# A delta layer's triangular solves: two groups of heads solved one after the other, or all six heads in one

## The chip, the cores and the metric

The kernel runs on the 8 cores of one Trainium2 chip, the same program on each; every core works on its own half of one of four sequences and exchanges nothing with the others. The time is the device time of the slowest core, in microseconds (us).

## What is computed

The input x is 4 sequences of 1024 tokens with 128 channels. A gated delta layer with 6 heads comes first, then six layers of local attention and a feed-forward part, which the change leaves alone. The delta layer, cut to its core:

```python
x = x + delta(layernorm(x)); x = x + local_layers(layernorm(x))
def step(S, inp):                                   # one token; S is 128 x 32 per head
    q_t, k_t, v_t, g_t, b_t = inp
    S = S * jnp.exp(g_t)[..., None, None]
    corr = jnp.einsum('bhk,bhkv->bhv', k_t, S)
    u = (v_t - corr) * b_t[..., None]
    S = S + k_t[..., None] * u[:, :, None, :]
    return (S, jnp.einsum('bhk,bhkv->bhv', q_t, S))
S, o = lax.scan(step, S0, (qt, kt, vt, gt, bt))
```

The kernel does not go token by token. For each head and each chunk of 128 tokens it inverts a unit lower-triangular matrix of 128 x 128 (identity plus the weighted products of keys), and then needs one step of the state per chunk.

## The kernel before

**Stages.** `delta_layer` goes through the tokens in steps `t`: t = -1 only loads and normalises, t = 0 and t = 1 do the full work on 512 tokens (4 chunks, NB = 4) each, t = 2 finishes the last output. They are called stage 0 (t = 0) and stage 1 (t = 1) here. Each ends with `nc.all_engine_barrier`. Within one, the order of every engine's work is written out by hand, and semaphores tie the engines together.

**The inversion.** The six heads form two groups of three (HG = 3). Of every triangular matrix the diagonal blocks of 32 x 32 are cut out (`lower_blocks`, into `lb`), written to HBM and read back so that each block lies in one partition: 3 heads x 4 chunks x 4 blocks = 48 partitions a group, `sub_a`. Group 0 uses partitions 0 to 47, group 1 partitions 64 to 111. POOL has filled `sub_t` with identities. On them DVE solves the two 16 x 16 triangles of each block by substitution: `substitute(g, j)`, for j = 0 to 14, is a product into `sub_p` and a subtraction from `sub_t`, so 30 instructions a group. While it solves group 1, DVE also does a query product (`weigh_queries(0)` at j = 5) and transposes group 0's loaded inverse (`turn_loaded(0)` at j = 14). SP stores the inverse of a group to HBM (`inverse<-sub_t`) when `solved` says so and loads it back in the layout of tokens, `tc`.

**The joins.** Inverses of 16 become those of 32, 64 and 128 (TO_32, TO_64, TO_128) by two products a level. `first_products` (PART) is a product of a block of `at` with a known inverse; DVE takes it out of PSUM into `p1`, scaled; `second_products` (JOINED) multiplies that by the other inverse; DVE takes it in `join_32`, `join_64` or `join_128`. At the end `whole_w` (WHOLE_W) multiplies the whole inverse `tt` by the keys `kb`. The constant JOIN_ORDER says in which order PE and DVE go through these, `OUTPUT_AFTER` and `NORM_AFTER` behind which of them PE puts the pieces of the previous stage's output (`sums_o`, `output`, `mean_1`, `variance_1`) and of the next stage's layer norm (`turn_x`, `mean_x`, `variance`). DVE has its parts of these (`gated_o`, `residual`, `centre_1`, `centre`) behind the same entries. ACT spreads the joined blocks into `th` and `tt` (`spread_upper`, `spread_diagonal`), group 0, then `take_x` or `inverse_o`, then group 1.

**Lines.** In the profile the solve is L1294 and L1297, `turn_loaded` L1339, the takes of PART L1365, `join_32` L1318 and L1320, the negated copies of `join_64` and `join_128` L1300, `weigh_queries` L1273. On PE, PART is L638 (32), L646 (64), L655 (128), JOINED L675 (32), L681 and L686 (64), L693 (128), `whole_w` L664, `turn_x` L431. On POOL L1039 scales the queries, and L1102 and L1105 scale the keys once `solved` allows it. A float32 matmul appears as two records in the trace and as one in a listing of the program.

## Time and profile before

| | us |
|---|---|
| time, median of 3 runs (914.25 to 915.56) | 914.87 |
| the profiled execution, its own time | 917.21 |
| its span, core 0, the slowest | 915.3 |
| spans of the other cores | 901.5 to 911.5 |
| busy: PE, weight loads, DVE, ACT, POOL | 808.0, 580.7, 679.9, 569.6, 428.5 |
| delta layer, until the local layers begin | about the first 320 of the span |

The profile is one execution, taken on each core; times on a timeline count from the span's start. A row of a timeline gives the start, the time until the end of the last instruction merged into it, the engine, the line, the operation, what it writes and reads, the shape, the number of instructions, and in square brackets how long the engine had been idle and what ended that. "issue" there means that the engine waited for nothing that the profile shows. PEclk is the granted clock of TensorE as a share of 2.4 GHz. The local layers take two thirds of the span with PE busy throughout; the change lies in the delta layer alone.

### The profile page before, as it was taken

To read this page: it belongs to the slowest core of one execution; us is meant where nothing else is said; L and a number is where in the kernel's file an instruction comes from. 1 tells how busy PE (TensorE), PEld (TensorE's weight loads), DVE (VectorE), ACT (ScalarE), POOL (GpSimd) and SP (SyncE) were. 2 spreads that over 40 slices of the span, in tenths; PEclk is the share of its full clock that TensorE was granted. 3 is DMA by queue.
4 is the path that set the end of the run, shared out by engine and by line. 5 is a ranking of instruction groups with operands and counts; after the bars stand their busy time and mean duration, and the time that the engine had idled before them with its cause. 6 is when DMAs were issued, how large, how long until landed. Compare 5 with 4: busy or idle time off the path is not lost. (4 is left out here: it accounts for less than half of the span.)

```text
span 915.3 us, 23628 instructions; the slowest of 8 cores (901.5 to 915.3 us)
## 1 busy us (share of the span) xinstructions
PE 808.0 (88%) x8913; PEld 580.7 (63%) x8913; DVE 679.9 (74%) x1304; ACT 569.6 (62%) x1192; POOL 428.5 (47%) x476
## 2 busy tenths in 40 slices
PE   4496598798498859999999999999999999999984
PEld 2295583485486415676777777767677767777763
DVE  1767635869762379888888888888888888888753
ACT  2746335547342336776778777867777777777763
POOL 2781504876500058554555465545555555455400
PEclk9767577869657569999999999999999999999996
DMA  3002100001102141235223522352235222222210
GB/s 93 1 1 49 23 2 1 1 1 35 37 1 93 62 143 47 70 84 158 51 65 88 154 57 67 71 171 51 64 72 170 58 65 57 66 53 61 62 43 15
DMA packets 57168, 56.37 MB, mean 62 GB/s; under 512 B 22880, under 2 KB 55392, under 8 KB 56288
## 3 DMA queue, kind: packets, MB, share of 16 engines
q1 hardware_dynamic: 57056, 54.86, 22.6%
q8 instruction: 72, 1.18, 0.6%
q14 instruction: 40, 0.33, 0.1%
HBM read 21.10 MB, written 1.90 MB: 25 GB/s over the span
## 5 line engine op out<-in xcount | busy, mean ns | idle before, releaser
L1809 POOL TENSOR_TENSOR turn<-prod 128x512 f32<-128x512 f32 x120 | 152.8, 1273 | 231.5 <-DVE prod L1866 231.3
L1866 DVE TENSOR_TENSOR prod<-banks,tabs 128x1024 f32<-128x1024 f32 x120 | 146.2, 1220 | 26.2 <-PE banks L1552 25.8
L1818 POOL TENSOR_TENSOR turn<-turn,rs 128x512 f32<-128x512 f32 x120 | 122.6, 1043 | 6.9 <-ACT rs L1721 6.9
L1552 PE MATMUL banks<-w2s,y 128*128 128x512 f32 x240 | 122.9, 593 | 0.0
L1883 DVE TENSOR_REDUCE ss<-sq 128x8 f32<-128x512 f32 x120 | 81.6, 683 | 2.8
L1570 PEld LDWEIGHTS banks<-msk,turn 128*128 128x128 f32 x480 | 55.5, 140 | 43.1 <-issue 42.3
L1697 ACT ACTIVATE sq<-banks 128x512 f32<-128x512 f32 x120 | 69.6, 580 | 12.7 <-DVE prod L1866 12.6
L1615 PEld LDWEIGHTS banks<-v,pt 128*32 128x32 f32 x1920 | 49.7, 108 | 43.1 <-ACT ot L1754 22.0
L1570 PE MATMUL banks<-msk,turn 128*128 128x128 f32 x480 | 74.0, 277 | 3.4 <-ACT ot L1754 2.1
L1552 PE MATMUL banks<-act_room,y 128*128 128x512 f32 x120 | 65.9, 639 | 9.8 <-ACT sq L1697 6.4
L1249 DVE SCALAR_TENSOR_TENSOR room<-room,cw 128x512 f32<-128x512 f32 (+1 forms) x84 | 60.7, 787 | 12.2 <-issue 7.1
L1740 ACT ACTIVATE qt<-banks 128x512 f32<-128x512 f32 x60 | 35.9, 598 | 50.9 <-PE banks L1570 50.9
L1615 PE MATMUL banks<-v,pt 128*32 128x130 f32 x1920 | 66.1, 277 | 0.0
L1594 PE MATMUL banks<-kx,qt 128*32 128x128 f32 x1920 | 64.9, 276 | 0.0
L1594 PEld LDWEIGHTS banks<-kx,qt 128*32 128x32 f32 x1920 | 48.8, 109 | 18.9 <-issue 18.9
L1898 DVE COPY kx<-banks 64x512 f32<-64x512 f32 x60 | 41.7, 694 | 13.1 <-PE banks L1570 12.1
L1732 ACT ACTIVATE kx<-banks 64x512 f32<-64x512 f32 x60 | 35.2, 586 | 24.9 <-PE banks L1570 24.9
L1904 DVE TENSOR_REDUCE mx<-banks 128x8 f32<-128x512 f32 x60 | 41.2, 687 | 8.3 <-PE banks L1594 5.7
L1747 ACT ACTIVATE pt<-banks 128x512 f32<-128x512 f32 x60 | 35.8, 597 | 14.2 <-PE banks L1603 14.1
L1635 PE MATMUL banks<-ot,w2s 128*128 128x128 f32 x320 | 42.6, 276 | 1.5 <-ACT ot L1754 1.5
L1917 DVE TENSOR_TENSOR att<-banks,rc 128x512 f32<-128x512 f32 x60 | 41.5, 692 | 2.1
L1908 DVE TENSOR_TENSOR e<-banks,mx 128x512 f32<-128x512 f32 x60 | 41.5, 692 | 2.1
(231 smaller groups left out, 1793.8 us busy)
## 6 DMA issues: line engine op xcount, KB each, us to landing
v<-v_tok SPq DMA_DIRECT2D x360, 65.0 KB, 2.0
w2s<-in_weights SPq DMA_DIRECT2D x4, 2713.5 KB, 13.2
v<-v_tok SPq DMA_DIRECT2D x236, 32.5 KB, 1.9
act_room<-in_weights SPq DMA_DIRECT2D x1, 2713.5 KB, 12.4
act_room<-in_weights SPq DMA_DIRECT2D x1, 2048.0 KB, 9.5
w1s<-in_w SPq DMA_DIRECT2D x1, 966.0 KB, 7.5
lower<-room SPq DMA_DIRECT2D x12, 64.0 KB, 1.8
sub_a<-lower SPq DMA_DIRECT2D x4, 192.0 KB, 2.9
```

The source lines that it names most:

```text
L1249: ins = v.scalar_tensor_tensor(dst, pre[0:m, n % PRE, s.start + tap:tap + C], cw[0:m, n, tap:tap + 1], dst, ALU.mult, ALU.add)
L1552: pe.matmul(a_bank(n), shifted(y, t), w[t // MT % WSLOTS][:, at:at + 512], start=True, stop=True).then_inc(proj_done, 1)
L1570: last = pe.transpose(turn_bank[:, i * P:(i + 1) * P], src[:, i * P:(i + 1) * P], ident)
L1594: last = pe.matmul(sc[n * WIN:(n + 1) * WIN, i * P:(i + 1) * P], qt[:, j, n * WIN:(n + 1) * WIN], keys, start=False, stop=True, skip_group ...
L1615: last = pe.matmul(pv[n * WIN:(n + 1) * WIN, i // 2, i % 2 * 2:i % 2 * 2 + 2, :], pt[:, s % 2, i, n * WIN:(n + 1) * WIN], v2[:, h, n, :, i ...
L1635: last = pe.matmul(out_bank, w[t // MT % WSLOTS][:, at:at + P], ot[:, s % 3, i, :], start=(h == 0 and i == 0), stop=(h == 1 and i == UP - 1))
L1697: a.activation(sq[:, r % 2, :, :].rearrange("p h d -> p (h d)"), a_bank(3 * s + kind), ACT.Square)\
L1809: gp.tensor_tensor(turn[:, r % ROTS, :, :].rearrange(halves, s=2), prod[:, r % 2, 0, :, :].rearrange(halves, s=2), prod[:, r % 2, 1, :, :] ...
L1818: gp.tensor_tensor(turn[:, r % ROTS, :, :], turn[:, r % ROTS, :, :], along(rs[:, s % 2, kind, :], DH), ALU.mult).then_inc(rot_done, 1)
L1866: v.tensor_tensor(prod[:, r % 2, :, :, :], a_bank(n).rearrange("p (h d) -> p h d", h=HU).unsqueeze(1) .to_broadcast([P, 2, HU, DH]), tabs[ ...
L1883: v.tensor_reduce(ss[:, s % 2, kind, :], sq[:, r % 2, :, :], AX.X, ALU.add).then_inc(red_done, 1)
L1898: v.tensor_copy(kx[HI, s % 2 * UP:(s % 2 + 1) * UP, 1, at:at + NW, :], turn_bank[HI, :].rearrange("p (i n k) -> p i n k", i=UP, n=NW))\
```

## The change

The two solves become one. `substitute(j)` works on partitions 0 to 111 at once, on the same number of elements in each; the 16 partitions between the groups hold zeros (`sub_a`, set once by POOL at t = -1) and identities. DVE waits for both groups' blocks, does `weigh_queries(0)` in the solve and the other five behind it, and then transposes group 0's inverse. SP waits for one `solved`, issues both stores, and then waits for and issues the loads in turn. JOIN_ORDER alternates between the groups at each level, and the pieces of layer norm and output have other places.

```diff
-JOIN_ORDER = ((PART, TO_32, 0), (JOINED, TO_32, 0), (PART, TO_64, 0), (PART, TO_32, 1), (JOINED, TO_64, 0),
-              (JOINED, TO_32, 1), (PART, TO_128, 0), (PART, TO_64, 1), (JOINED, TO_128, 0), (JOINED, TO_64, 1),
-              (WHOLE_W, TO_128, 0), (PART, TO_128, 1), (JOINED, TO_128, 1), (WHOLE_W, TO_128, 1))
+JOIN_ORDER = ((PART, TO_32, 0), (PART, TO_32, 1), (JOINED, TO_32, 0), (JOINED, TO_32, 1), (PART, TO_64, 0),
+              (PART, TO_64, 1), (JOINED, TO_64, 0), (JOINED, TO_64, 1), (PART, TO_128, 0), (PART, TO_128, 1),
+              (JOINED, TO_128, 0), (WHOLE_W, TO_128, 0), (JOINED, TO_128, 1), (WHOLE_W, TO_128, 1))
...
-OUTPUT_AFTER = ((JOINED, TO_64, 0), (JOINED, TO_32, 1), (PART, TO_128, 0), (JOINED, TO_128, 0))
-
-NORM_AFTER = ((JOINED, TO_64, 0), (PART, TO_128, 0), (JOINED, TO_128, 0))
+OUTPUT_AFTER = ((JOINED, TO_32, 1), (PART, TO_64, 1), (JOINED, TO_64, 1), (PART, TO_128, 1))
+
+NORM_AFTER = ((JOINED, TO_32, 1), (JOINED, TO_64, 0), (PART, TO_128, 0))
...
                         for g, heads in enumerate(groups):
-                            sp.wait_ge(solved, g + 1)
+                            if g == 0:
+                                sp.wait_ge(solved, 1)
                             sp.dma_start(scratch_t[g].rearrange(by_block, k=NBL), whole_of(sub_t[g]))\
                                 .then_inc(t_stored[g], 16)
+                        for g, heads in enumerate(groups):
                             sp.wait_ge(t_stored[g], 16)
...
+                            g.memset(room_a_s[:], 0.0).then_inc(zeros_set, 1)
+                            g.wait_ge(zeros_set, 2)
...
-                    for n, sub in enumerate(sub_t):
-                        g.memset(whole_of(sub), 0.0).then_inc(eye_ready, 1)
-                        g.wait_ge(eye_ready, 2 * n + 1)
-                        g.memset(whole_of(sub)[:, 0:BL * BL:BL + 1], 1.0).then_inc(eye_ready, 1)
-                        g.wait_ge(eye_ready, 2 * n + 2)
+                    eyes = whole_of(room_t_s[both])
+                    g.memset(eyes, 0.0).then_inc(eye_ready, 1)
+                    g.wait_ge(eye_ready, 1)
+                    g.memset(eyes[:, 0:BL * BL:BL + 1], 1.0).then_inc(eye_ready, 1)
+                    g.wait_ge(eye_ready, 2)
...
-                    for g, heads in enumerate(groups):
+                    for g in range(len(groups)):
                         v.wait_ge(a_loaded[g], 16)
-                        v.wait_ge(eye_ready, 2 * g + 2)
-                        for j in range(HALF - 1):
-                            if g and j == 5:
-                                weigh_queries(0)
-                            if g and j == 14:
-                                turn_loaded(g - 1)
-                            ins = substitute(g, j)
-                            if j + 2 < HALF:
-                                link(ins)
-                        ins.then_inc(solved, 1)
-
-                    weighed_after = {(JOINED, TO_32, 0): range(1, 4), (PART, TO_32, 1): range(4, H1)}
+                    v.wait_ge(eye_ready, 2)
+                    for j in range(HALF - 1):
+                        if j == 5:
+                            weigh_queries(0)
+                        ins = substitute(j)
+                        if j + 2 < HALF:
+                            link(ins)
+                    ins.then_inc(solved, 1)
+                    for h in range(1, H1):
+                        weigh_queries(h)
+                    turn_loaded(0)
+
```

The order of PE's work at the start of the block products of stage 0, before:

```order
38 L638 MATMUL banks<-tc,at 32x16 x48
39 L675 MATMUL banks<-tc,room 32x16 x48
40 L646 MATMUL banks<-tc,at 32x32 x24
41 L638 MATMUL banks<-tc,at 32x16 x48
42 L681 MATMUL banks<-room,tc 32x32 x4
```

PE's order at the same place with the change (L642 is the former L638, L679 the former L675, L650 the former L646, L435 is `turn_x`):

```order
38 L642 MATMUL banks<-tc,at 32x16 x96
39 L679 MATMUL banks<-tc,room 32x16 x96
40 L435 MATMUL banks<-msk,xin 128x128 x4
41 L650 MATMUL banks<-tc,at 32x32 x48
42 L685 MATMUL banks<-room,tc 32x32 x4
```

All 192 matmuls of the 32 level now stand in one row; before, 24 matmuls of the 64 level and, further down, `turn_x` stood among them.

DVE's order around the end of the solve of stage 0, before:

```order
107 L1339 STREAM_TRANSPOSE tc<-tc 128x128 x3
108 L1294 TENSOR_TENSOR sub_p<-sub_a,sub_t 48x30
109 L1297 TENSOR_TENSOR sub_t<-sub_t,sub_p 48x2x15
110 L1365 TENSOR_TENSOR room<-banks,t 128x4x16 x3
111 L1318 TENSOR_TENSOR tc<-tc,banks 128x4x16
```

And with the change:

```order
77 L1300 TENSOR_TENSOR sub_p<-sub_a,sub_t 112x30
78 L1303 TENSOR_TENSOR sub_t<-sub_t,sub_p 112x2x15
79 L1279 TENSOR_TENSOR pm<-pm,banks 128x128 x5
80 L1345 STREAM_TRANSPOSE tc<-tc 128x128 x3
81 L1371 TENSOR_TENSOR room<-banks,t 128x4x16 x3
82 L1345 STREAM_TRANSPOSE tc<-tc 128x128 x3
```

The transposes of group 0's inverse moved from inside the last solve to behind it and behind five query products; group 1's follow the takes of group 0's first products.

## Rows read from the trace of the kernel before

**Rows 1.** DVE timeline, stage 0: transposes after the inverse's trip.
```profile
103.96 0.70 DVE L1339 STREAM_TRANSPOSE tc<-tc 128x128 f32<-128x128 f32 x3 [2.44 <-DMA tc<-inverse]
```

**Rows 2.** DVE and POOL timelines, stage 1: the solves and what lies beside them.
```profile
214.80 0.19 DVE L1294 TENSOR_TENSOR sub_p<-sub_a,sub_t 48x30 f32<-48x30 f32 x1
...
221.72 1.36 DVE L1297 TENSOR_TENSOR sub_t<-sub_t,sub_p 48x126 f32<-48x126 f32 x1
...
229.47 0.20 DVE L1294 TENSOR_TENSOR sub_p<-sub_a,sub_t 48x30 f32<-48x30 f32 x1
...
239.28 0.19 DVE L1297 TENSOR_TENSOR sub_t<-sub_t,sub_p 48x30 f32<-48x30 f32 x1
...
242.15 1.84 DVE L1273 TENSOR_TENSOR pm<-pm,banks 128x512 f32<-128x512 f32 x3
...
218.88 8.10 POOL L1039 TENSOR_TENSOR act_room<-act_room,rs 128x512 f32<-128x512 f32 x6 [4.70 <-ACT rs L959]
```

**Rows 3.** SP timeline: loads of blocks, stores and loads of the inverse.
```profile
79.27 0.32 SPq L412 DMA_DIRECT2D sub_a<-lower  x1
86.78 0.32 SPq L416 DMA_DIRECT2D inverse<-sub_t  x1
89.26 0.38 SPq L419 DMA_DIRECT2D tc<-inverse  x1
96.40 0.30 SPq L416 DMA_DIRECT2D inverse<-sub_t  x1
...
216.73 0.32 SPq L412 DMA_DIRECT2D sub_a<-lower  x1
```

**Rows 4.** DMA issues of 195 to 260: size, median us to landing.
```profile
sub_a<-lower SPq DMA_DIRECT2D x2, 192.0 KB, 2.9
...
tc<-inverse SPq DMA_DIRECT2D x2, 192.0 KB, 2.8
```

**Rows 5.** PE timeline, block products of stage 0.
```profile
95.69 1.48 PE L638 MATMUL banks<-tc,at 32*32 32x16 f32 x96 [6.71 <-DVE tc L1339]
...
100.09 1.11 PE L646 MATMUL banks<-tc,at 32*32 32x32 f32 x33 [1.17 <-issue]
104.42 1.47 PE L638 MATMUL banks<-tc,at 32*32 32x16 f32 x94 [3.22 <-DVE tc L1339]
107.93 0.18 PE L638 MATMUL banks<-tc,at 32*32 32x16 f32 x1 [2.04 <-issue]
...
116.92 1.49 PE L646 MATMUL banks<-tc,at 32*32 32x32 f32 x48
118.34 2.82 PE L693 MATMUL banks<-tt,room 64*64 64x64 f32 x24
...
124.88 4.26 PE L664 MATMUL banks<-tt,kb 128*128 128x128 f32 x24
129.07 1.43 PE L655 MATMUL banks<-wt,at 64*64 64x64 f32 x21
...
131.83 2.94 PE L664 MATMUL banks<-tt,kb 128*128 128x128 f32 x24
```

**Rows 6.** PE timeline, block products of stage 1.
```profile
243.75 0.95 PE L646 MATMUL banks<-tc,at 32*32 32x32 f32 x27 [1.55 <-issue]
...
250.19 0.21 PE L681 MATMUL banks<-room,tc 32*32 32x32 f32 x1 [1.62 <-issue]
...
266.53 5.08 PE L664 MATMUL banks<-tt,kb 128*128 128x128 f32 x24
...
274.30 2.94 PE L664 MATMUL banks<-tt,kb 128*128 128x128 f32 x24
```

**Rows 7.** PE timeline of core 4, stage 0.
```profile
105.44 0.18 PE L638 MATMUL banks<-tc,at 32*32 32x16 f32 x1 [1.77 <-issue]
...
109.42 0.83 PE L675 MATMUL banks<-tc,room 32*32 32x16 f32 x46 [0.22 <-issue]
```

**Rows 8.** Windows, stage 0: busy us of PE, PEld, DVE, ACT, POOL, then PEclk.
```profile
126.00:128.00 2.00, 2.00 (x13) 2.00 (x13) 0.69 (x3) 0.60 (x1) 0.00 (x0) 0.58 0.00 0
```

More of the change, by code:

```diff
@@ L265, in delta_layer @@
         groups = [range(h, h + HG) for h in range(0, H1, HG)]
-        sub_a, sub_t, sub_p = [[room_s[g * P // 2:g * P // 2 + BLOCKS] for g in range(len(groups))]
-                               for room_s in (sb("sub_a", [P, 2 * HALF_STEP]), sb("sub_t", [P, 2 * HALF_STEP]),
-                                              sb("sub_p", [P, 2 * (HALF // 2) ** 2]))]
+        both = slice(0, P // 2 + BLOCKS)
+        room_a_s, room_t_s = sb("sub_a", [P, 2 * HALF_STEP]), sb("sub_t", [P, 2 * HALF_STEP])
+        room_p_s = sb("sub_p", [P, 2 * (HALF // 2) ** 2])
+        sub_a, sub_t = [[room_s[g * P // 2:g * P // 2 + BLOCKS] for g in range(len(groups))]
+                        for room_s in (room_a_s, room_t_s)]
         def halves_of(sub):
@@ L1099, in _ @@
                     g.wait_ge(kt_ready, H1)
-                    g.wait_ge(solved, len(groups))
+                    g.wait_ge(solved, 1)
                     for h in range(H1):
@@ L1286, in lower_blocks, with substitute @@
                         v.tensor_tensor(lb[:, h, :, :], lb[:, h, :, :], beta_rows(h, BL), ALU.mult).then_inc(lb_ready, 1)
-                    def substitute(g, j):
+                    def substitute(j):
                         below = HALF - 1 - j
-                        part = sub_p[g][:, 0:2 * below * (j + 1)].rearrange("p (q i n) -> p q i n", q=2, i=below)
-                        shape = [BLOCKS, 2, below, j + 1]
-                        a_half, t_half = halves_of(sub_a[g]), halves_of(sub_t[g])
+                        part = room_p_s[both, 0:2 * below * (j + 1)].rearrange("p (q i n) -> p q i n", q=2, i=below)
+                        shape = [both.stop, 2, below, j + 1]
+                        a_half, t_half = halves_of(room_a_s[both]), halves_of(room_t_s[both])
                         link(v.tensor_tensor(part, a_half[:, :, j + 1:HALF, j:j + 1].to_broadcast(shape),
@@ L1369, in _ @@
                                 (join_32, join_64, join_128)[i](h)
-                        for h in weighed_after.get((kind, i, g), ()):
-                            weigh_queries(h)
                         if (kind, i, g) == (JOINED, TO_32, 1):
```

## The prediction

> **What bounds the kernel now.** I read four views in this order: the DVE timeline around the solve, the SP timeline with the DMA issues, the PE timeline of the block products, and the granted clock. They show a chain with three links in each of the two stages, called stage 0 (70 to 140 us) and stage 1 (205 to 285 us). Every stage ends at a barrier of all engines, so what ends a stage later ends the run later; nothing after it makes up for it. All cores run the same program.
>
> Link one is DVE. It solves group 0, then group 1: the second solve of stage 0 runs from the store of the first at 86.78 to its own store at 96.40, that of stage 1 from 229.47 to the store at about 239.5 [rows 1 to 3]. Link two is the trip through HBM: store the inverse, load it back as `tc`. In stage 0 it ends with the transposes at 103.96, 7.6 us after the solve [rows 1]. Link three is PE with the products: from the end of its last stop it runs without a wait worth naming until the last `whole_w` begins, 107.93 to 131.83 (23.9 us) and 250.19 to 274.30 (24.1 us) [rows 5, 6]. That start of the last `whole_w` is my mark; what follows it does not change.
>
> Two details of link three decide the sum. The first is the stops marked "issue", where PE waits for no semaphore and no engine: in stage 0 one that ends at 100.09, with 15 of 48 records of the first 64-level product behind it, and one of 2.04 us that ends at 107.93 before the last two records of the second 32-level product [rows 5]. Between them lie 33 + 94 = 127 records. In stage 1 they end at 243.75 and 250.19, and 27 + 96 + 4 = 127 records lie between [rows 6]. So PE stops at fixed places of its own instruction stream, 127 records apart, and not at an event elsewhere. I read this as the supply of instructions: blocks of 127 records (weight load and matmul each), of which the next comes no sooner than some 4 us after the one before has begun. Core 4 gives the 4 us: its stop ends at 105.44, and 128 records on, at 109.42, it hesitates again for 0.22 us [rows 7]. The second detail is the clock. In this phase PE is granted 1.2 GHz; it rises to 2.4 at about 127.5 in stage 0 [rows 8], and in stage 1 behind the first `whole_w`, which takes 5.08 us where the second takes 2.94 [rows 6]; in both that is some 20 us after the second stop ended.
>
> **What the change does to link one.** One solve of 30 instructions replaces two. It works on 112 partitions in place of 48, on as many elements in each. I price it as a group alone: the second solve took 9.6 us in stage 0 and 10.0 in stage 1, each with one query product in it, which stays, and with the transposes of `tc` (0.70 us), which go out [rows 1, 3]; 8.9 and 9.3 us remain. It must now wait for both groups' blocks. The load of the second was issued at 79.27 and 216.73, and takes 2.9 us to land [rows 3, 4]: the solve starts at 82.2 and 219.6, where in stage 1 group 0's began at 214.8. What POOL does over its start in stage 0 is small (query products on a quarter of the columns); I add 0.3, an estimate. It ends at 82.2 + 8.9 + 0.3 = **91.4, against 96.4**.
>
> In stage 1 POOL scales the queries from 218.88 for 8.10 us, six products of 1.35 us [rows 2]. The DVE instructions of the solve under them take 1.36 us in place of 0.28 (row 221.72): one DVE instruction gets through for each of POOL's. The first solve took 14.7 us; one without a query product (0.6) is worth 8.7, so the collisions cost 6.0 [rows 2]. The single solve starts 0.7 us into this stretch, so five such collisions are left, of about 1.1 us: 5.5, or 3.5 if two short instructions fit between two of POOL's, since the first ones are the shortest. I take 5.1. It ends at 219.6 + 9.3 + 5.1 = **234.0, against 239.5** (range 232 to 235).
>
> **Link two.** SP now issues both stores, then waits and issues both loads. Store 0 was seen 2.5 us after its issue (86.78 to 89.26) [rows 3]; a load of `tc` takes 2.8 to land [rows 4]. With the second store in the same queues behind it: 2.5 + 2.8 + 0.7 = 6.0 (bounds 5.3 and the 7.6 measured for group 1). So the first transposes, T0, come at **97.4** and **240.0**. The second group's load lands a microsecond later, and DVE has group 0's products to take first, so it costs nothing. The five query products now stand ahead of the transposes: 1.84 us for three on 512 columns [rows 2], 3.1 for five, inside these 6 us; without that cover they would cost 3.1. From here on PE has nothing to do until T0: before, it did group 0's first levels while group 1's inverse was under way.
>
> **Link three.** After T0 PE must do what it did after its second stop (23.9 and 24.1), and what it did before that: 32-level products of group 0, both kinds, its first 64-level product, and group 1's first 32-level product. Three of these step on by 1.3 us and one by 1.45 [rows 5]: 5.35. PE starts 0.45 after T0 (103.96 to 104.42) [rows 1, 5], and waits an estimated 0.9 between group 0's and group 1's first product, since DVE takes group 0's results before it transposes group 1: 1.35. Group 1's first 128-level product now lies ahead of the clock's rise; it took 1.43 fast and costs 2.82 slow [rows 5]: 1.4. Without stops: 23.9 + 5.35 + 1.35 + 1.4 = 32.0, and 32.2 in stage 1.
>
> Now the stops. All four 32-level products stand in one row, 384 records at 15 ns (1.48 us for 96). Boundaries keep their places: the first some 80 records into the phase, at T0 + 1.7. The next block comes 4 us on, at T0 + 5.6, and PE reaches its end at T0 + 4.4: a stop of 1.2. The following block is all 32-level products, 2.0 us of work against 3.9 of supply: 1.9. The third holds the rest of them, the turn of x or the first sum, and 64-level products at 31 ns (1.49 us for 48): 3.2 of work, a stop of 0.7. In stage 1 the fourth holds the output product and the joins of the 64 level, an estimated 2.9: a stop of 1.0; in stage 0 the 2 us average of x covers it. Sum: 3.8 and 4.8. From T0 to the mark: 35.8 and 37.0.
>
> The Trainium skill speaks of this too. Its page "Runtime: NRT & Kernel Launch", section "Instruction fetch mechanics", says that instructions come in 16 KiB blocks of 256, and that crossing a block's boundary is mostly hidden. The block's size agrees with the 127 pairs of records; that crossing is hidden does not agree with the 2.04 us row. By that rule the sum would be without the stops, which is the second rival.
>
> In stage 1 the change also adds a wait on DVE: `gated_o` now stands after the 32-level joins and needs ACT, which first spreads group 0's blocks. I estimate it at T0 + 13.4 to 14.7; behind it wait the takes of the 64-level products. PE finishes these at T0 + 15.5 because of its stops, so it is covered, and would cost up to 2 us without them. The store of zeros on POOL at the start of a stage is one pair in place of two, and its new zeros for `sub_a` lie under the first loads; nobody waits for either: nothing.
>
> **Sum.** Stage 0: 97.4 + 35.8 = 133.2 against 131.8: +1.4. Stage 1: 240.0 + 37.0 = 277.0 against 274.3: +2.7. Together **+4.1 us**. The profiled execution took 917.21 (span 915.3) and would take 921.3; on the median of 914.87 this is **919.0**. DVE is spared 5 us of solving a stage; it comes back as PE work that is no longer done under the second solve and its trip.
>
> **The rivals.**
> (a) *The clock rises sooner.* In my sum it rises 20 us after the third stop, at T0 + 34. If it rises 20 us after the second, as before, that is T0 + 30: the second half of a 128-level join and a `whole_w` at 2.94 in place of 4.26 or 5.08 [rows 5, 6], 2.0 and 2.9 us less: 914.1, no change. For it: that the second stop was the last sizeable one before says nothing of what a third would do. Against: nothing of its size stood in those 20 us.
> (b) *No stops.* If the blocks are there by the time PE has idled before T0, the 8.6 us of stops are gone: 910.4, and lower still with an early clock, faster than before. Against it: before, PE had idled 6 us ahead of 95.69 just so, and stopped after 207 records all the same [rows 5].
> (c) *The clock rises too late*, after the last `whole_w`, if the stops of the 64 level put it off: 5.08 in place of 2.94, twice: +4.3, and the last products slower too: 924. It decides from a rise later than T0 + 37.
>
> **How the numbers follow.** The forecast has 0.65, with a range of its own of 916 to 922 (T0 a microsecond either way in each stage, stops between 2.5 and 5.6 us each). (a) has 0.15, (b) 0.08, (c) 0.12. The range leaves out (b) and the upper half of (c): 913.5 to 924.5. This kernel's measurement can tell 0.2%, 1.8 us, from no change. Slower by more than that: most of the forecast and (c), 0.72; the same: (a) and the forecast's edge, 0.17; faster: (b) and the luckiest part of (a), 0.11.
>
> **What would show it.** The solve's end near 91.4 and 234; the first transposes of `tc` at 97.4 and 240; three stops marked "issue" in stage 0 and four in stage 1, 127 records apart; the last `whole_w` at 133 and 277. The prediction is wrong if these stops are missing or under half as long, if the granted clock rises before T0 + 30, or if an instruction on 112 partitions takes longer than one on 48.

## The result, and the profile after

| | before | after |
|---|---|---|
| time, median of 6 runs each, side by side (us) | 914.54 (913.65 to 915.56) | 918.23 (917.57 to 919.83) |
| ratio after to before, 95% interval | | 1.0043 (1.003 to 1.0055) |
| the profiled execution, its own time | 917.21 | 917.57 |
| its longest span | 915.3 (core 0) | 915.8 (core 6) |

The kernel became slower by 3.7 us by the medians and by 3.9 by the ratio (2.7 to 5.0), where 4.1 had been forecast. The two profiled executions differ by 0.36 us only; the timed runs carry the verdict, and the traces tell where the time lies.

The DVE timeline after, stage 0, core 6 (start, length, engine, line, operation, output and inputs, shapes, count, idle time before it and what ended it):

```profile
82.86 0.20 DVE L1300 TENSOR_TENSOR sub_p<-sub_a,sub_t 112x30 f32<-112x30 f32 x1 [4.81 <-DMA sub_a<-lower]
...
91.90 0.19 DVE L1303 TENSOR_TENSOR sub_t<-sub_t,sub_p 112x30 f32<-112x30 f32 x1
92.01 1.07 DVE L1279 TENSOR_TENSOR pm<-pm,banks 128x128 f32<-128x128 f32 x5
97.93 0.70 DVE L1345 STREAM_TRANSPOSE tc<-tc 128x128 f32<-128x128 f32 x3 [4.85 <-DMA tc<-inverse]
```

The one solve starts at 82.86 and ends at 92.09, and an instruction on 112 partitions takes what one on 48 took (0.19 us for 30 elements in both, [rows 2]). The transposes of group 0's inverse come 5.84 us later; of those DVE is idle 4.85. At 103.96 [rows 1] it was group 1's inverse that was turned. Counted from the last product of the lower blocks on DVE, as a mean of the eight cores, the second inverse to be turned comes 3.4 and 3.3 us sooner than before (22.1 in place of 25.5 in stage 0, 27.5 in place of 30.8 in stage 1), but the first comes about 2 us later (19.9 in place of 17.8, 25.3 in place of 23.4). The SP timeline after, same place, shows the trip between them:

```profile
92.12 0.78 SPq L419 DMA_DIRECT2D inverse<-sub_t  x2
94.74 1.12 SPq L423 DMA_DIRECT2D tc<-inverse  x2
```

Both stores go out together, and both loads 2.62 us later, which answers to the 2.5 us of one store before [rows 3]. The second store costs next to nothing.

The POOL and DVE timelines after, stage 1:

```profile
218.14 8.07 POOL L1045 TENSOR_TENSOR act_room<-act_room,rs 128x512 f32<-128x512 f32 x6 [4.70 <-ACT rs L963]
...
219.20 0.26 DVE L1300 TENSOR_TENSOR sub_p<-sub_a,sub_t 112x30 f32<-112x30 f32 x1 [5.06 <-DMA sub_a<-lower]
...
219.74 1.15 DVE L1300 TENSOR_TENSOR sub_p<-sub_a,sub_t 112x56 f32<-112x56 f32 x1
...
221.18 1.19 DVE L1300 TENSOR_TENSOR sub_p<-sub_a,sub_t 112x78 f32<-112x78 f32 x1
222.40 1.28 DVE L1303 TENSOR_TENSOR sub_t<-sub_t,sub_p 112x78 f32<-112x78 f32 x1
223.71 1.38 DVE L1300 TENSOR_TENSOR sub_p<-sub_a,sub_t 112x96 f32<-112x96 f32 x1
225.13 1.21 DVE L1303 TENSOR_TENSOR sub_t<-sub_t,sub_p 112x96 f32<-112x96 f32 x1
...
233.40 3.07 DVE L1279 TENSOR_TENSOR pm<-pm,banks 128x512 f32<-128x512 f32 x5
239.81 0.70 DVE L1345 STREAM_TRANSPOSE tc<-tc 128x128 f32<-128x128 f32 x3 [3.34 <-DMA tc<-inverse]
```

Five instructions of over 1.1 us stand in the solve, all under POOL's scaling of the queries (218.14 to 226.21); the same forms take 0.2 to 0.3 us later in the solve. The solve lasts 14.3 us against 9.2 in stage 0.

The PE timeline after, stage 0, from the first product behind the trip to the last weight product, the mark:

```profile
98.39 1.48 PE L642 MATMUL banks<-tc,at 32*32 32x16 f32 x96 [8.81 <-DVE tc L1345]
100.52 1.48 PE L642 MATMUL banks<-tc,at 32*32 32x16 f32 x96 [0.65 <-DVE tc L1345]
101.79 0.41 PE L679 MATMUL banks<-tc,room 32*32 32x16 f32 x14
102.50 1.91 PE L679 MATMUL banks<-tc,room 32*32 32x16 f32 x128 [0.30 <-issue]
106.23 0.88 PE L679 MATMUL banks<-tc,room 32*32 32x16 f32 x50 [1.82 <-issue]
107.04 1.11 PE L435 MATMUL banks<-msk,xin 128*128 128x128 f32 x4
108.08 2.61 PE L650 MATMUL banks<-tc,at 32*32 32x32 f32 x90
...
120.78 2.50 PE L659 MATMUL banks<-wt,at 64*64 64x64 f32 x21
...
125.73 4.12 PE L668 MATMUL banks<-tt,kb 128*128 128x128 f32 x24
...
131.31 2.94 PE L668 MATMUL banks<-tt,kb 128*128 128x128 f32 x24
```

and of stage 1:

```profile
244.66 1.91 PE L679 MATMUL banks<-tc,room 32*32 32x16 f32 x128 [0.48 <-issue]
248.11 0.82 PE L679 MATMUL banks<-tc,room 32*32 32x16 f32 x44 [1.55 <-issue]
...
253.42 1.52 PE L458 MATMUL banks<-ot,wo1s 128*128 128x128 f32 x4 [0.45 <-DVE ot L1140]
...
267.62 4.82 PE L668 MATMUL banks<-tt,kb 128*128 128x128 f32 x24
...
273.91 2.27 PE L668 MATMUL banks<-tt,kb 128*128 128x128 f32 x18
```

The reader should see three things. PE is idle 8.81 us before the first product; before, it had been idle 6.71 there and then did group 0's first levels ([rows 5]: 95.69 to about 101) while group 1's inverse was under way. There are two stops marked "issue" in each stage, 128 records apart, of 0.30 and 1.82 and of 0.48 and 1.55 us; the third and fourth that were forecast are missing, on all eight cores. And the mark of this core stands at 131.31 and 273.91, 2 and 3 us ahead of the forecast, where core 0 of before had 131.83 and 274.30 [rows 5, 6].

Windows after give the clock's rise (window, its length, busy us and instructions of PE, PEld, DVE, ACT, POOL, then PEclk, DMA share, GB/s):

```profile
126.00:128.00 2.00, 2.00 (x10) 2.00 (x11) 0.25 (x1) 0.10 (x1) 0.00 (x0) 0.50 0.00 0
128.00:130.00 2.00, 2.00 (x19) 1.88 (x18) 0.00 (x0) 1.21 (x3) 0.00 (x0) 0.94 0.01 4
...
270.00:272.00 2.00, 2.00 (x13) 2.00 (x13) 0.00 (x0) 0.95 (x2) 0.00 (x0) 0.60 0.00 0
```

A mean of 0.94 in two microseconds that began at 0.5 puts the rise 0.24 us into them, at 128.2; a mean of 0.60 puts it at 271.6. That is 22.0 and 23.5 us behind the starts of PE's work after the second stop; before it had been 19.8 (107.93 to 127.7, [rows 5, 8]).

One core of one execution is a poor measure here, since its place differs from core to core. So I used another for the comparison of kernels: on each core, the time from the end of the last product of the lower blocks on DVE (which does not depend on the solve) to the start of the last weight product, as a mean over the eight cores of the profiled execution; single cores differ in it by up to 3 us. It is given as "lower blocks to mark". For before it is 53.9 us in stage 0 and 58.5 in stage 1, for after 54.2 and 59.8: 1.6 us more in all. A second profiled execution of the kernel after (below) gives 55.3 and 60.1, 3.1 more. So the measure is good to about 1.5 us in the sum. It leaves out what follows: from the last weight product of stage 1 to the span's end the cores of before took 628.5 to 641.1 us and those of after 630.6 to 641.9 (means 636.2 and 636.7; 638.6 in the second execution of after). The time is that of the slowest core, so it holds a part that the measure does not see.

### The profile page after: what moved, and what is told of

It reads as the page before. It is cut to its first block and busy times, and to the rows that moved or that the text cites. A ratio compares the mean times of both kernels' runs of the same rounds, so it can differ in the third digit from the quotient of the medians.

```text
span 915.8 us, 23561 instructions; the slowest of 8 cores (907.0 to 915.8 us)
## 1 busy us (share of the span) xinstructions
PE 810.7 (89%) x8913; PEld 583.6 (64%) x8913; DVE 662.5 (72%) x1244; ACT 569.2 (62%) x1192; POOL 427.5 (47%) x473
## 5 line engine op out<-in xcount | busy, mean ns | idle before, releaser
L1751 ACT ACTIVATE pt<-banks 128x512 f32<-128x512 f32 x60 | 35.8, 597 | 13.8 <-PE banks L1607 13.8
```

## The experiments

All ratios are to the kernel before, run on the same chip in turn. "Timed" is the ratio less one times the median of before there.

| kernel | lower blocks to mark, stage 0, stage 1 (us) | ratio (95%) | timed (us) |
|---|---|---|---|
| before | 53.9, 58.5 | 1 | 0 |
| after | 54.2, 59.8 | 1.0043 (1.003 to 1.0055) | +3.9 |
| e7, after again | 55.3, 60.1 | 1.0038 (1.0008 to 1.0068) | +3.5 |
| e1, one solve, old order | 54.6, 59.5 | 1.0018 (1.0008 to 1.0027) | +1.6 |
| e2, two solves, new order | 56.8, 62.8 | 1.0076 (1.0057 to 1.0094) | +7.0 |
| e3, after, PE kept busy | 54.2, 59.6 | 1.0032 (1.0021 to 1.0044) | +2.9 |
| e4, before, PE kept busy | 53.1, 58.2 | 0.9989 (0.998 to 0.9998) | -1.0 |
| e5, no scaling | 55.0, 58.4 | 0.9986 (0.9948 to 1.0024) | -1.3 |
| e9, e5 and weighing behind | 53.7, 54.5 | 0.9953 (0.9927 to 0.9978) | -4.3 |
| e6, work in the gap | 50.7, 63.9 | 1.0029 (1.0002 to 1.0057) | +2.7 |
| e8, e6 with one wait mended | 51.4, 59.3 | 0.9982 (0.9962 to 1.0001) | -1.6 |
| e10, e8 and scaling behind the solve | 50.6, 56.2 | 0.9957 (0.9936 to 0.9978) | -3.9 |
| e11, e10 and gating later | 50.8, 54.9 | 0.9884 (0.9838 to 0.993) | -10.6 |

### e1 and e2: each half of the change alone

e1 is the kernel after with the three tables of before. e2 is the kernel before with the three tables of after (and the weighings of queries 1 to 3 behind the first 32-level products, which the new order needs).

```diff
 e1, from the kernel after:
-JOIN_ORDER = ((PART, TO_32, 0), (PART, TO_32, 1), (JOINED, TO_32, 0), (JOINED, TO_32, 1), (PART, TO_64, 0),
+JOIN_ORDER = ((PART, TO_32, 0), (JOINED, TO_32, 0), (PART, TO_64, 0), (PART, TO_32, 1), (JOINED, TO_64, 0),
...
 e2, from the kernel before:
-JOIN_ORDER = ((PART, TO_32, 0), (JOINED, TO_32, 0), (PART, TO_64, 0), (PART, TO_32, 1), (JOINED, TO_64, 0),
+JOIN_ORDER = ((PART, TO_32, 0), (PART, TO_32, 1), (JOINED, TO_32, 0), (JOINED, TO_32, 1), (PART, TO_64, 0),
...
-                    weighed_after = {(JOINED, TO_32, 0): range(1, 4), (PART, TO_32, 1): range(4, H1)}
+                    weighed_after = {(PART, TO_32, 0): range(1, 4), (PART, TO_32, 1): range(4, H1)}
```

> The changed kernel with JOIN_ORDER, OUTPUT_AFTER and NORM_AFTER of the kernel before: the single solve alone. Theory A (what costs is that no product can be done before the one trip of the inverse is over, so all of them lie behind it; their order among themselves hardly matters): first transposes of the inverse as in the changed kernel, the last whole_w 34 us later give or take 1, time within 2 us of the changed kernel's 918.2. Theory B (the dense row of 32-level products, with its stops, is what costs): the old order spreads them, saves 2 to 3 us a stage, time 912 to 914, not above before.

> The kernel before with the changed JOIN_ORDER, OUTPUT_AFTER and NORM_AFTER, two solves kept; the query products 1 to 3 on DVE move one entry forward (behind the first 32-level product of group 0), or PE and DVE would wait for each other. Theory A: PE stands at group 1's first product until the second trip is over, so everything but one product of 1.3 us lies behind it, and that trip ends 6 us later than the single solve's: last whole_w some 4 to 5 us a stage later than before, time 922 to 926. Theory B (only the merged solve costs, the order gains by overlap): time 910 to 914.

Measured: e1 1.0018 (1.0008 to 1.0027), e2 1.0076 (1.0057 to 1.0094). The new order with two solves costs 7 us, and e2's PE timeline of stage 0, core 0, shows where:

```profile
95.43 1.48 PE L638 MATMUL banks<-tc,at 32*32 32x16 f32 x96 [7.39 <-DVE tc L1339]
103.32 1.48 PE L638 MATMUL banks<-tc,at 32*32 32x16 f32 x96 [6.41 <-DVE tc L1339]
```

After the first product PE is idle for 6.41 us, because group 1's product now stands ahead of all that group 0 could do under group 1's solve and trip. With one solve that cover is gone anyway. The time forecast for e2, 922 to 926, was met (922.68); its mark came 2.9 and 4.4 us later, where 4 to 5 were forecast. The solve alone (e1) costs 1.6 us, with a median of 916.06: theory A had the mark 34 us behind the first transposes, give or take 1 (34.6 and 33.8 as means of the cores), which came, and a time within 2 us of 918.2, which it misses by 0.1; theory B, 912 to 914 and not above before, fell. From e1 to the whole change is another 2.3 us by the times (3.9 less 1.6), while the lower blocks to the mark show nothing (54.6 and 59.5 against 54.2 and 59.8). The interval of e1 ends at 1.0027 where that of after begins at 1.003, but e7's (1.0008 to 1.0068) holds most of e1's. So a price of the order by itself, once there is one solve, is likely and not shown.

### e3 and e4: is it PE's idleness?

Both put written matmuls of 128x512, with their result unused, into PE's idle ahead of the first product. e3 is the kernel after with seven, e4 the kernel before with five.

```diff
                     pe.wait_ge(kt_ready, H1)
+                    for _ in range(7):
+                        pe.matmul(join_banks[0], ident, msk[:, 0:4, :].rearrange("p m n -> p (m n)"), start=True, stop=True)
                     pe.wait_ge(pm_ready, 1)
```

> The changed kernel with seven float32 matmuls of 128x512 on constants put in front of the block products on PE, in the stretch of 6 to 8 us in which PE is idle; their result is overwritten. Theory A (TensorE's lower clock in this phase is worth as much as the change cost; it fell because PE was idle during solve and trip): granted clock 1.0 from the first product on, 128-level products 1.4 in place of 2.8 us, whole_w 2.9 in place of 4.8, last whole_w 5 to 7 us a stage sooner, time 904 to 909, below the kernel before. Rival: the products hang on DVE's takes and on the instruction supply, not on the array's clock: under 2 us a stage, 914 to 918.

> The kernel before with five such matmuls in the same place, where PE idles 6 us ahead of the first product. Its later gaps (2 to 3 us for the second inverse, and the stop of 2 us) stay. Theory A: the clock stays high through group 0's products, and falls again or not in the later gaps: 2 to 6 us a stage, time 903 to 911. Rival (clock not what binds): 912 to 915.

Measured: e3 1.0032, e4 0.9989; the first lies within the interval of the kernel after, the second is a gain of 1.0 us. So the clock theory's 904 to 909 and 903 to 911 fell, and the rivals' 914 to 918 and 912 to 915 held (medians 917.82 and 913.69). The PE timeline of e3, stage 0, core 5:

```profile
88.18 6.28 PE L755 MATMUL banks<-msk 128*128 128x512 f32 x14 [0.69 <-ACT wt L922]
96.96 1.01 PE L642 MATMUL banks<-tc,at 32*32 32x16 f32 x96 [2.50 <-DVE tc L1347]
98.64 1.32 PE L642 MATMUL banks<-tc,at 32*32 32x16 f32 x96 [0.67 <-DVE tc L1347]
101.17 1.90 PE L679 MATMUL banks<-tc,room 32*32 32x16 f32 x128 [1.21 <-issue]
104.90 1.05 PE L679 MATMUL banks<-tc,room 32*32 32x16 f32 x64 [1.83 <-issue]
```

and stage 1:

```profile
243.64 0.94 PE L642 MATMUL banks<-tc,at 32*32 32x16 f32 x88 [0.67 <-DVE tc L1347]
245.45 0.22 PE L642 MATMUL banks<-tc,at 32*32 32x16 f32 x5 [0.86 <-issue]
...
249.18 1.16 PE L679 MATMUL banks<-tc,room 32*32 32x16 f32 x72 [1.95 <-issue]
```

This settles what the stops are tied to. Seven written matmuls are 14 records, and the stop of stage 0, which had come behind 14 records of the second kind, now comes ahead of all of them: 14 sooner. In stage 1 it comes behind 96 + 88 = 184 records in place of 96 + 96 + 20 = 212: 28 sooner, since stage 0's 14 count as well. The stops keep their place in PE's instruction stream, 128 records apart, and shift with what is written ahead of them. From the end of one to the end of the next are 3.73 us in e3 (101.17 to 104.90, 245.45 to 249.18) and 3.73 and 3.45 after; I had taken 4; over all cores and both executions of the kernel after it is 3.45 to 4.01.

The clock answers too. The first product is fast (1.01 us against 1.48), the second already slower on the way (1.32), and the windows of e3 on the same core give 0.73 from 98 to 100 and 0.50 from 100 on:

```profile
98.00:100.00 2.00, 1.32 (x96) 1.25 (x97) 1.28 (x6) 0.00 (x0) 2.00 (x3) 0.73 0.04 8
100.00:102.00 2.00, 0.83 (x63) 0.82 (x64) 0.37 (x2) 0.00 (x0) 2.00 (x3) 0.50 0.00 0
...
128.00:130.00 2.00, 2.00 (x12) 1.88 (x12) 0.00 (x0) 0.64 (x2) 0.00 (x0) 0.59 0.00 0
```

Work ahead of the trip held the 2.4 GHz for one more product; it fell to 1.2 in the small products all the same and came back as late as ever (PEclk is 0.59 from 128 to 130). So the idle stretch is lost as time, and filling it with something useless gives nothing back that the times can show in e3, and 1.0 us in e4. In e4 the ten records put ahead moved the stops too: their sum from the first transposes to the mark is 1.8 and 2.2 us as a mean of the cores, where before had 3.4 in both stages, so that gain can't be put down to the clock. What the change would cost if the clock stayed high throughout these products, no run shows: in e3 it fell all the same.

### e5 and e9: what the collisions with POOL cost

e5 is the kernel after with POOL scaling one column of each query in place of 512; it leaves the scaling of the queries out, so its output is not that of the layer. e9, which leaves it out too, also moves the weighing that stands inside the solve behind it.

```diff
-                        g.tensor_tensor(q, q, rs[:, n % 2, s], ALU.mult).then_inc(q_ready, 1)
+                        g.tensor_tensor(q[:, 0:1], q[:, 0:1], rs[:, n % 2, s][:, 0:1], ALU.mult).then_inc(q_ready, 1)
...
 e9 only:
-                        if j == 5:
-                            weigh_queries(0)
...
-                    for h in range(1, H1):
+                    for h in range(H1):
                         weigh_queries(h)
```

> The kernel after, with POOL's scaling of the queries in stage 1 (L1045, 8.07 us x6 in the profile after) done on one column in place of 512, so the queries are left unscaled. Theory: the long instructions of DVE in the solve of stage 1 (1.15 to 1.38 us in place of 0.2 to 0.3, and the weighing of 3.07 in place of 1.07) come from POOL working at the same time. Then the solve of stage 1 falls from 14.3 to about 9.3 us and the last weight product of stage 1 starts about 5 us earlier, counted from the end of the lower blocks; stage 0, whose solve has no scaling beside it, changes by less than 0.3. Time: about 913 (918.2 - 5). Rival: the solve's end is set by something else, or the stage waits for another thing once it is short; then the time stays within 1.5 us of 918.

> The kernel e5 (the queries scaled on one column only, so left unscaled) with the one weighing that stands inside the solve on DVE moved behind it. Theory: in e5 POOL no longer held DVE up, but that weighing waited 3.35 us for PE's products inside the solve. With it behind, the solve of stage 1 takes 8.9 to 9.3 us as in stage 0 (14.3 in the kernel after, 12.6 in e5), the first transposes come 5 us sooner after the lower blocks, and so does the last weight product: 55 against 59.8 to 60.1; time about 5 us under the kernel after, 913. Rival: PE's query products and key turns end so late that the block products wait for them, and the last weight product gains less than 2.5 us on e5's 58.4.

Measured: in e5 the long instructions are gone, and still the solve of stage 1 takes 13.0 us (mean of eight cores; 14.4 and 14.8 in the two executions of after). The DVE timeline of e5, core 7, stage 1, shows the wait that had been hidden:

```profile
227.54 0.69 DVE L1279 TENSOR_TENSOR pm<-pm,banks 128x512 f32<-128x512 f32 x1 [3.35 <-PE banks L618]
```

`weigh_queries(0)` waits 3.35 us inside the solve for PE's query product (3.35 to 4.71 on the eight cores). So in the trace the 5 us expected of stage 1 did not come: it gains 1.4 to 1.7, as the rival, another wait behind the first, would have it. The time does not decide: its ratio of 0.9986 is 4.8 us under e7's on the same chip, near the 5 us forecast, but its interval is 3.5 us to either side and overlaps e7's. With that wait moved as well, e9's solve takes 8.6 us, stage 1 goes from 59.8 and 60.1 to 54.5 (55 was forecast), and the time is 0.9953 of before (0.9927 to 0.9978), 8 us less than the kernel after by the two ratios. The collisions and the weighing inside the solve are together worth 5.3 to 5.6 us of stage 1; the collisions alone 1.4 to 1.7 of them. The weighing alone was not tried. That the time fell by 8 where the trace has 6 to 7 in both stages is within the intervals.

### e6 and e8: useful work in the gap

If filling the gap with idle work gives nothing, moving real work there should. e6 has the next norm's turn and mean (stage 0) and the gated output's sums (stage 1) on PE ahead of the first product, and what follows them between earlier levels; ACT and DVE take their parts accordingly. In e8 one of them, stage 1's variance, stands later again.

```diff
-OUTPUT_AFTER = ((JOINED, TO_32, 1), (PART, TO_64, 1), (JOINED, TO_64, 1), (PART, TO_128, 1))
+OUTPUT_AFTER = ((PART, TO_32, 1), (JOINED, TO_32, 0), (JOINED, TO_32, 1), (PART, TO_64, 1))      e6
+OUTPUT_AFTER = ((PART, TO_32, 1), (JOINED, TO_32, 0), (JOINED, TO_32, 1), (JOINED, TO_64, 1))    e8
...
-NORM_AFTER = ((JOINED, TO_32, 1), (JOINED, TO_64, 0), (PART, TO_128, 0))
+NORM_AFTER = ((JOINED, TO_32, 1), (PART, TO_32, 0), (PART, TO_32, 1))
...
+                    if ahead:
+                        turn_x()
+                        mean_x()
+                    if behind:
+                        sums_o(0)
                     for kind, i, g in JOIN_ORDER:
...
                     if behind:
                         squares_o(0)
+                        inverse_o(0)
+                    if ahead:
+                        take_x()
+                        square(1, every)
```

> The kernel after, with work that PE does between the levels of block products moved into PE's idle 6 us between the end of the solve and the return of its result: the turning and the mean of the next layer's norm in stage 0, the sums of the gated output in stage 1; the rest of that work stands between other levels, earlier than in the kernel after. Theory: the 6 us of the trip through DRAM are empty on PE, and what is put there is taken off the stretch from the first transposes to the last weight product: about 3 us in stage 0 and 2 to 3 in stage 1. Time: about 912.5, below the kernel before. Rival one: the moved operations wait for ACT or DVE, which are behind in that stretch, and hold up the first transposes: no gain, 918. Rival two: the empty 6 us are filled but the products then run longer at the low clock or the stops come at other places: gain under 1.5 us, 917.

> The kernel after itself, unchanged, as the control for the two others on the same chip: 918.2 us, 1.0043 of the kernel before, with the interval of 1.003 to 1.0055 narrowed. If it comes out near 1.002, the order of the levels (which stood at 1.0018 with the old order) has no price of its own; if it stays above 1.003, it has one of about 2 us.

> The kernel e6 with one operation of stage 1 moved back: the variance of the finished tokens stands behind the second group's 64-level joins, not ahead of them. Theory: in e6 stage 0 gained 3.5 us or more, counted from the end of the lower blocks to the last weight product (50.7 against 54.2), but stage 1 lost 3.7, because PE waited 5.84 us at that variance for squares that ACT had queued behind its spreads. Without that wait stage 1 comes out at the kernel after's 59.8 to 60.1 or up to 2 less, and the time falls by 3.5 to 5.5 from the kernel after's: 913 to 915, at or just below the kernel before. Rival: the wait only moves to the second group's joins, which need the same spreads; stage 1 then stays 2 us or more above the kernel after and the time at 916.5 to 918.

Measured: e7, the control, 1.0038. e6 gained in stage 0 what was expected (50.7 against 54.2 and 55.3) and lost it in stage 1 (63.9 against 59.8 and 60.1), so the time forecast, below the kernel before, did not come. Its PE timeline, stage 0 and then stage 1, core 7:

```profile
92.28 1.08 PE L435 MATMUL banks<-msk,xin 128*128 128x128 f32 x4 [5.04 <-DVE pm L1285]
94.05 2.08 PE L440 MATMUL banks<-xt,msk 128*128 128x512 f32 x2 [0.69 <-ACT xt L797]
98.27 1.48 PE L642 MATMUL banks<-tc,at 32*32 32x16 f32 x96 [2.15 <-DVE tc L1351]
...
258.02 0.79 PE L444 MATMUL banks<-lsq,msk 128*128 128x128 f32 x2 [5.84 <-ACT lsq L786]
```

In stage 0 two operations of 3.2 us stand in the gap and the first product waits no longer than for its data. In stage 1 PE waits 5.84 us for squares that ACT could only do behind its spreads, which its own timeline shows without a break to 257.8:

```profile
246.28 1.93 ACT L913 ACTIVATE wt<-tc 32x128 f32<-32x128 f32 x6 [9.84 <-DVE tc L1332]
...
253.93 3.84 ACT L920 ACTIVATE tt<-tc 32x128 f32<-32x128 f32 x12
```

Neither of the rivals on record had this wait; they looked at the first transposes. With it moved (e8), stage 1 is back at 59.3 and the time at 0.9982 (0.9962 to 1.0001): at the kernel before or a little under it, and with a median of 913.38 where 913 to 915 was forecast.

### e10 and e11: a version that beats both

e10 takes e8 and lets POOL scale stage 1's queries behind the solve. ACT writes the norms into the queries' squares, so that it need not wait for POOL; the key turns and the gated output's sums stand ahead of the query products; products 4 and 5 with their weighings stand between the first two block products. e11 puts the gating and its followers one place later.

```diff
+                    if behind:
+                        g.wait_ge(solved, 1)
                     for n in range(H1):
                         normalise_queries(n)
...
                         if (kind, i, g) == (PART, TO_32, 1):
+                            if behind:
+                                pe.wait_ge(ostd_ready, 2)
+                            for h in range(late, H1):
+                                query_products(h)
                             pe.wait_ge(pm_ready, 4)
...
 e11, from e10:
-OUTPUT_AFTER = ((PART, TO_32, 1), (JOINED, TO_32, 0), (JOINED, TO_32, 1), (JOINED, TO_64, 1))
+OUTPUT_AFTER = ((JOINED, TO_32, 0), (JOINED, TO_32, 1), (PART, TO_64, 1), (PART, TO_128, 0))
```

> The kernel e8, and in stage 1 POOL scales the queries behind the solve in place of during it; with it the key turns stand on PE ahead of the query products, two of the six query products and their weighings stand between the first block products, and the norms are written into the keys' square buffer, so that ACT need not wait for POOL. Nothing is left out. Theory: the solve of stage 1 takes 9 us (14.3 in the kernel after), and PE does query products in the idle of the trip; about 2 us of query products come into the stretch behind the first transposes, so stage 1 gains 3 to 4 on e8 and the time is 910 to 912, below the kernel before. Rival: POOL's scaling and the keys' weighting end so late, or hold up DVE's takes, that the first weight product waits: gain on e8 under 1 us.

> The kernel e10 with the four operations of the gated output in stage 1 one place later each on DVE and PE: gating behind the first group's 32-level joins, output behind the second group's, mean behind the second group's 64-level products, variance behind the first group's 128-level products. Theory: in e10 the gating's 4.1 us on DVE (237.5 to 241.4, each instruction about 1 us beside POOL's keys) stand ahead of the joins whose results ACT's 11.5 us of spreads wait for, so all behind them is late by it. With it behind, the spreads start 2 to 4 us sooner, stage 1 falls from 56.2 to about 53.5 and the time by 2 to 3: 908 to 909.5, ratio 0.993 to the kernel before. Rival: the output's product then makes PE wait in a place where ACT's spreads hid it in e10, or the second group's joins are what the spreads wait for: gain under 0.7.

Measured: e10 0.9957 (0.9936 to 0.9978), 3.9 us under the kernel before, with a median of 911.30 where 910 to 912 was forecast; e11 0.9884 (0.9838 to 0.993), where 0.993 was forecast. The solve of stage 1 takes 8.6 us in both, as in e9, with all the work done. The POOL, PE and DVE timelines of e10, core 0, show where the scaling went and what it meets there:

```profile
225.66 7.39 POOL L1070 TENSOR_TENSOR act_room<-act_room,kd 128x512 f32<-128x512 f32 x6 [14.49 <-DVE sub_t L1331]
```

```profile
227.07 5.77 PE L618 MATMUL banks<-act_room 128*128 128x128 f32 x32 [2.30 <-POOL act_room L1070]
233.11 1.01 PE L642 MATMUL banks<-tc,at 32*32 32x16 f32 x96 [0.27 <-DVE tc L1373]
234.05 2.23 PE L618 MATMUL banks<-act_room 128*128 128x128 f32 x16
```

```profile
238.39 1.02 DVE L1168 SCALAR_TENSOR_TENSOR ot<-ot,nw,sg 128x128 f32<-128x128 f32 x1
239.33 1.13 DVE L1167 TENSOR_TENSOR ot<-ot,u0t 64x128 f32<-64x128 f32 x1
```

PE's query products fill the trip, and the first block product starts 0.27 us behind them, at 2.4 GHz (1.01 us; PEclk is 1.00 from 233 to 240). The gating, 0.3 us an instruction in the kernel after, now takes about 1 us each beside POOL's keys. e11 moved it behind the first joins: stage 1 fell by 1.3 us more (forecast 2.7), since three or four of the four instructions stayed at about 1 us on seven of the eight cores, and the stops fell otherwise: their sum from the first transposes to the mark, as a mean of the cores, rose from 1.7 us in e10 to 3.4. Its ratio to before is lower than its trace accounts for (1.1 us less than e10 in the trace, 6.7 by the ratios); its interval is 4.2 us to either side, so of e11 against e10 only the direction may be believed. Both are faster than the kernel before beyond their intervals. That the merged solve is what wins here is not shown: the scaling behind the solve and the query products in the trip were not tried with two solves, whose first lost 6.0 us to the same collisions by the prediction's reading of [rows 2].

## Why the prediction was right, and where it was off

The direction and the size of the whole were right: slower, by about 4 us. By its own steps:

- **The solve.** Start 82.2 and 219.6: measured 82.86 and 219.20. End 91.4 and 234.0: measured 92.09 and 233.48. The length priced as one group's alone (8.9 and 0.3; 9.3 and 5.1) was 9.2 and 14.3. An instruction on 112 partitions costs what one on 48 does.
- **The collisions.** Five costing about 1.1 us were forecast; five that took 1.15 to 1.38 in place of 0.2 to 0.3 came, about 1 us each. The reason, POOL beside DVE, is shown by e5 and e9. What the working did not see is that taking them away alone gives little, since the weighing inside the solve would wait next.
- **The trip.** 6.0 forecast, 5.84 and 6.33 measured, 6.0 as the mean of eight cores. T0 97.4 and 240.0 against 97.93 and 239.81.
- **The stops, the term that was mis-sized.** 3.8 and 4.8 us were forecast, in three and four stops; 2.12 and 2.03 came on core 6 (2.3 and 2.9 as means of the eight cores), in two. The first was forecast at 1.2 and was 0.30 and 0.48 (0.5 and 1.0 as means; three cores had 1.74 to 2.04 in stage 1). On core 6, stage 0, PE came to it as forecast (T0 + 4.3 against 4.4), but the block was there at T0 + 4.6, some 3 us after PE had begun the one before, and not 4. The second was right (1.9 against 1.82 and 1.55). The third was an error in the sum of work: the block behind it holds 50 small products (0.88), the turn (1.11) and 74 of the 64 level at 29 ns (2.15), which is 4.1 us and not 3.2, so its successor is there in time. The prediction had called itself wrong with stops under half as long: on core 6, 2.03 of 4.8 is that and 2.12 of 3.8 is not; by the means of the cores neither is.
- **The clock.** Forecast at T0 + 34, measured at T0 + 30.3 and T0 + 31.8. That is rival (a) in part: the third stop, behind which the rise had been counted, did not come. The first weight product still took 4.12 and 4.82, so little of (a)'s 2.0 and 2.9 us came in. Group 1's first 128-level product, before the rise, was indeed slow (2.50 us for 21 of its 24 records in stage 0); the prediction's 2.82 was read from the row of another product of the same shape, L693 in [rows 5].
- **From T0 to the mark.** 35.8 and 37.0 forecast; 33.4 and 34.1 on core 6, 34.3 and 34.4 as means of eight cores. On core 6 the stops are 1.7 of the 2.4 us and 2.8 of the 2.9.
- **`gated_o`.** The wait was forecast as covered; DVE waited 1.70 us for ACT ahead of it, and PE 0.45 (row 253.42). A miss of half a microsecond.
- **The marks.** +1.4 and +2.7 were forecast. As means of eight cores, 131.2 against 130.8 and 273.8 against 271.8: +0.4 and +2.0. The measure from the lower blocks on gives +1.6 in one execution and +3.1 in another. The forecast marks, 133.2 and 277.0, were worked out from core 0, whose marks before stood 1.0 and 2.5 us behind the mean of its execution; the measured means are 2.0 and 3.2 us short of them. The time came out as forecast (+3.7 against +4.1), but the sum did so with the stops too large by 1.5 to 2 us a stage. That the two agree so closely is in part luck. What makes up for it is not known: between the time and the measure 0.6 to 2.1 us are left, which is about what two executions of one kernel differ by, and the stretch behind the last mark, which the prediction took as unchanged, differs by more than that from core to core.

Of the rivals, (b), no stops at all, fell: the trace of after has stops on all eight cores. (c), a rise behind the last weight product, fell: that product takes 2.94 us in both stages on all eight cores of after.

The cause is then this. DVE was spared a solve and group 1's inverse was there about 3 us sooner; but group 0's came 2 us later, and PE's work on group 0, which had lain under group 1's solve and trip, lost that cover. e2 and e6 show both sides: giving up the cover without merging the solves costs 7 us (e2), and filling the new gap with real work brings back 3 to 4.5 us in stage 0 (e6, e8).

## What to carry to other kernels

Before merging two chains that run staggered, write down what each engine does under the second one: the merged chain must be shorter by more than that work, or something else must be moved into the gap in the same edit. When the long instructions of one wait are removed, look at once at the next wait in the same engine's order; here the price of a collision could be had back only after a weighing had been moved out of the solve. And work moved earlier on one engine must be checked on the others that feed it: PE stood 5.84 us for squares which ACT held behind 11.5 us of spreads.

## What was not expected of the hardware

PE's stops have fixed places in its instruction stream: 127 or 128 records apart, shifted by exactly 14 and 28 when 14 records were put ahead in each stage, and 0.2 to 2.6 us long in the block products (2.64 in e4, core 6, stage 1), where many of the records between are 32-level products of 15 ns. Moving work between levels moved which work they hit: in e6 and e8 the sum of stops from the first transposes to the mark was 1.4 and 1.7 us in stage 0 and 0.8 and 1.1 in stage 1 as a mean of the cores, against 2.3 and 2.9 after. The Trainium skill, page "Runtime: NRT & Kernel Launch", section "Instruction fetch mechanics", has blocks of 256 instructions, with which the distance agrees (128 records of a weight load and a matmul each); that crossing is mostly hidden agrees with the rows of the 64-level and weight products, where no stop stands in the trace of after, and not with those of the 32 level.

The granted clock fell from 2.4 to 1.2 GHz during the 32-level products although PE had worked for 6.28 us until 2.50 us before the first of them (e3), and came back 22.0 and 23.5 us after the second stop's end on core 6 of after, with no wait of PE over 0.5 us in between.

DVE with two inputs from SBUF and POOL at the same time took turns, one DVE instruction for each of POOL's of 1.35 us (1.15 to 1.38 us in place of 0.2 to 0.3; in e5, where POOL's are one column wide, none was long); its weighings, with one input from the banks, took 3.07 us for five beside POOL's keys (after, 233.40), no more each than before (1.84 for three, [rows 2]).
